# Two fused graph-attention layers: layer 0's probabilities turned in 32x32 blocks by VectorE and SBUF-to-SBUF transfers, all engine orders rewritten

**Trace summary.** How to read it: one execution, slowest core, us unless ns; L and a number is a source line. 1 busy time by engine, 2 the same in 40 slices (tenths; PEclk the granted TensorE clock), 3 DMA queues, 4 the chain that set the end, 5 groups by cost and what they waited for, 6 DMA issues and landing times.

```text
span 2466.3 us, 40779 instructions
## 1 busy us (share of the span) xinstructions
PE 2425.6 (98%) x14544; PEld 2003.8 (81%) x14544; DVE 1777.0 (72%) x5600; ACT 1278.4 (52%) x3602; POOL 774.0 (31%) x1022
## 2 busy tenths in 40 slices
PE   7999999999999999999999999999999999999995
PEld 5888888888888888888888888888888888888884
DVE  4667777767777777777677777687777777776766
ACT  4455445555455555455554455554555554555542
POOL 0133223332323332333332233323233323234322
PEclk9999999999999999999999999999999999999998
DMA  5010111110111101111101111101111111111000
GB/s 197 31 56 22 56 48 47 54 50 29 56 48 44 56 30 48 48 56 44 56 22 56 48 54 46 56 23 56 48 44 56 35 44 52 52 43 57 27 14 26
DMA packets 63179, 119.36 MB, mean 48 GB/s; under 512 B 6272, under 2 KB 22784, under 8 KB 58752
## 3 DMA queue, kind: packets, MB, share of 16 engines
q1 hardware_dynamic: 62976, 116.75, 13.5%
HBM read 83.17 MB, written 33.55 MB: 47 GB/s over the span
## 4 chain that ended last, share of the span: by engine, by line
PE 96%; DVE 1%; SPq 1%; ACT 1%; DMA 0%; issue 0%; POOL 0%; DVEq 0%
PE bank L199 25%; PE bank L201 24%; PE bank L200 24%; PE bank L383 6%; PE bank L404 5%; PE bank L540 5%; PE bank L393 5%; PE bank L319 1%; PE bank L502 1%; PE bank L584 1%; DVE x1n L935 0%; DMA x1n<-in_wkT 0%; ACT probs L680 0%; PE bank L341 0%; PE bank L329 0%
## 5 line engine op out<-in xcount | busy, mean ns | idle before, releaser
L1122 POOL TENSOR_TENSOR probs<-probs,rcp 128x512 f32<-128x512 f32 x256 | 297.3, 1182 | 1105.5 <-DVE rcp L887 1105.5
L680 ACT ACTIVATE probs<-probs,nmax 128x128 f32<-128x128 f32 x1024 | 397.0, 389 | 144.2 <-DVE nmax L877 144.2
L935 DVE STREAM_TRANSPOSE x1n<-x1T 32x512 f32<-32x512 f32 x512 | 359.6, 702 | 8.1 <-DMA out<-x1n 1.6
L877 DVE CUSTOM_DVE_ANT_0 probs<-bank,bias 128x128 f32<-128x128 f32 x1024 | 226.9, 286 | 40.0 <-issue 40.0
L857 DVE TENSOR_TENSOR v_sb<-bank,bv_b 128x512 f32<-128x512 f32 x128 | 87.8, 687 | 229.6 <-PE bank L404 172.9
L706 ACT ACTIVATE g_sb<-bank,consts 128x512 f32<-128x512 f32 x128 | 88.1, 688 | 309.8 <-PE bank L201 308.0
L199 PE MATMUL bank<-x_hi,wk_hi 128*128 128x512 f32 x512 | 209.2, 409 | 8.6 <-DVE x_lo L818 8.6
L199 PE MATMUL bank<-wv_hi,x_hi 128*128 128x512 f32 x512 | 208.6, 407 | 0.4 <-DVE wv_lo L843 0.4
L199 PE MATMUL bank<-x_hi,wm_hi 128*128 128x512 f32 x512 | 204.9, 400 | 3.0 <-DVE x1n L1000 2.4
L199 PE MATMUL bank<-wc_hi,x_hi 128*128 128x512 f32 x512 | 203.5, 397 | 0.0
L199 PE MATMUL bank<-x_hi,wq_hi 128*128 128x512 f32 x512 | 202.7, 396 | 0.0
(11 more groups left out here) (133 smaller groups left out, 5650.7 us busy)
## 6 DMA issues: line engine op xcount, KB each, us to landing
out<-x1n SPq DMA_DIRECT2D x128, 256.0 KB, 2.0
xn<-in_x SPq DMA_DIRECT2D x126, 256.0 KB, 5.0
xT_land<-in_xT SPq DMA_DIRECT2D x31, 1024.0 KB, 5.5
adj_sb<-in_adj SPq DMA_DIRECT2D x32, 256.0 KB, 2.9
v_sb<-in_wk SPq DMA_DIRECT2D x4, 256.0 KB, 5.1
xT_land<-in_xT SPq DMA_DIRECT2D x4, 256.0 KB, 6.1
xT_land<-in_wq SPq DMA_DIRECT2D x4, 256.0 KB, 7.8
probsT<-in_wv SPq DMA_DIRECT2D x4, 256.0 KB, 6.0
```

The source lines that it names most:

```text
L680: op = nc.scalar.activation(probs[:, k, :], probs[:, k, :], ACT.Exp, bias=nmax[:, k:k + 1], scale=-1.0, accum_out=sums[:, k:k + 1])
L877: op = nc.vector.tensor_tensor_reduce(out=probs[:, k, :], in0=bank[4 + h][:, (k % HALF) * P:(k % HALF + 1) * P], in1=bias0[:, k % HALF, :] ...
L935: op = nc.vector.transpose(x1n[b * BLK:(b + 1) * BLK, :, :] .rearrange("p g (c a s) -> p a c g s", c=C, a=P // BLK)[:, a, :, :, :], x1T[a ...
L1122: nc.gpsimd.tensor_tensor(probs[:, half, :], probs[:, half, :], rcp[:, half].unsqueeze(2).to_broadcast([P, HALF, P]), ALU.mult)\
```

**Timings so far.**

| what | value |
|---|---|
| time, median of 3 runs (lowest to highest) | 2469.9 us (2468.51 to 2470.04) |
| the profiled execution: its time, its span | 2468.04 us, 2466.3 us |
| granted TensorE clock, share of full speed | 0.995 |
| busy: TensorE matmul | 2425.6 us (98%), 14544 instructions |
| busy: VectorE | 1777.0 us (72%), 5600 instructions |
| busy: ScalarE | 1278.4 us (52%), 3602 instructions |
| busy: GpSimd | 774.0 us (31%), 1022 instructions |
| DMA | 63179 packets, 119.36 MB, mean 48 GB/s |
| chain of waits that ended last | TensorE 96%, VectorE 1%, ScalarE 1% |

**Task.**

```python
# layer 0: 8 heads of 64; x is (128, 128, 512), adjacency (128, 128, 128)
Q = (x @ W_q + b_q).reshape(B, N, H, hd)
K = (x @ W_k + b_k).reshape(B, N, H, hd)
V = (x @ W_v + b_v).reshape(B, N, H, hd)
scores = jnp.einsum('bihd,bjhd->bhij', Q, K) / jnp.sqrt(jnp.float32(hd))
soul_bias = (x @ w_g[:D])[:, :, None] + (x @ w_g[D:])[:, None, :] + b_g
scores = scores + (soul_bias + jnp.log(adjacency + EPS))[:, None, :, :]
attn = jax.nn.softmax(scores, axis=-1)
x1 = jnp.einsum('bhij,bjhd->bihd', attn, V).reshape(B, N, D) + x
# layer 1: one head of 512
q = x1 @ Wq + bq
k = x1 @ Wk + bk
scores = jnp.where(mask, -1e+18, jnp.einsum('bod,bid->boi', q, k) / denom)
attn = jnp.where(mask, 0.0, jax.nn.softmax(scores, axis=2))   # mask: adjacency == 0
y = x1 + jnp.einsum('boi,bie->boe', attn, x1) @ Wc
out = layernorm(y) * gamma + beta
```

**Modification.** The transposes of the probabilities leave TensorE. For each head pair VectorE turns every 32x32 block in place (`turned`), and 16 transfers of 32 partitions x 1 KB, issued by the sync engine's queue, put the blocks where they belong in `probsT`. ScalarE no longer copies `probsT`; it takes the copy of V out of PSUM from VectorE (V's bias is added later, in the sum with x). The low part of the next x goes from VectorE to GpSimd. `pv` of pairs 2 and 3, contexts 2 and 3 and the stores move to the following step, banks are dealt out anew, and each engine's order is rewritten.

```diff
+            def move_probs(t, c):
+                sp.wait_ge(s["dve_t"], nth("dve_t", t, c))
+                if c >= 2:
+                    sp.wait_ge(s["pe_pv"], nth("pe_pv", t, c - 2))
+                elif t > 0:
+                    sp.wait_ge(s["pe_pv"], nth("pe_pv", t - 1, c + 2))
+                for a in range(P // BLK):
+                    for b in range(P // BLK):
+                        sp.dma_start(probsT[c % 2][b * BLK:(b + 1) * BLK, a, :, :],
+                                     turned[a * BLK:(a + 1) * BLK, b, :, :]).then_inc(s_pt[c], 16)
...
# TensorE
-            def turn(t, c):
-                for h in range(2):
-                    pe.wait_ge(s["pool_p"], nth("pool_p", t, 2 * c + h))
-                    for k in range(HALF):
-                        mm = nc.tensor.transpose(bank[6 + h][:, k * P:(k + 1) * P],
-                                                 probs[:, h * HALF + k, :], ident[:, :])
-                    mm.then_inc(s["pe_t"], 1)
-            def pv(t, c, b):
-                pe.wait_ge(s["act_pt"], nth("act_pt", t, 2 * c + 1))
+            def pv(t, c):
+                pe.wait_ge(s_pt[c], 16 * PT_MOVES * (t + 1))
...
+                if w >= 0:                      # w = t - 2
+                    pe.wait_ge(s["dve_y"], nth("dve_y", w, 3))
+                else:
+                    pe.wait_ge(s["act_k"], nth("act_k", 0, 3))
+                project_k(t, 0)                 # writes bank 1
+                if w >= 0:
+                    context_rest(w)
...
+                pv(t, 0)
+                scores(t, 2)
+                yw(0)
+                yw(1)
+                project_k(t, 3)
+                pe.wait_ge(s["dve_sa"], nth("dve_sa", u))
+                turn_attention(u, False)
+                project_q(t, 3)
+                pe.wait_ge(s["dve_pv"], nth("dve_pv", t, 0))
+                pv(t, 1)
+                scores(t, 3)
+                pe.wait_ge(s["dve_tp"], nth("dve_tp", u))
+                context(u, 0)
+                context(u, 1)
+                yw(2)
+                yw(3)                           # writes bank 1: y_bank = (2, 3, 0, 1)[g]
...
# ScalarE
-            def turned(t, c):
-                for h in range(2):
-                    act.wait_ge(s["pe_t"], nth("pe_t", t, 2 * c + h))
-                    nc.scalar.activation(probsT[c % 2][:, h * HALF:(h + 1) * HALF, :]
-                                         .rearrange("p a b -> p (a b)"),
-                                         bank[6 + h][:, :], ACT.Copy).then_inc(s["act_pt"], 1)
+            def v_out(t, g):
+                act.wait_ge(s["pe_v"], nth("pe_v", t, g))
+                nc.scalar.activation(v_sb[:, g, :], bank[2 + g % 2][:, :], ACT.Copy).then_inc(s["act_v"], 1)
...
+                y_out(u, 2, False)
+                exps(t, 3, 0)
+                y_out(u, 3, False)
+                exps(t, 3, 1)
...
# VectorE
-            def v_out(t, g):
-                dve.wait_ge(s["pe_v"], nth("pe_v", t, g))
-                nc.vector.tensor_tensor(v_sb[:, g, :], bank[2 + g % 2][:, :], bv_b[:, :], ALU.add)\
-                  .then_inc(s["dve_v"], 1)
+            def turn(t, c):
+                dve.wait_ge(s["pool_p"], nth("pool_p", t, 2 * c + 1))
+                if c > 0:
+                    dve.wait_ge(s_pt[c - 1], 16 * PT_MOVES * (t + 1))
+                elif t > 0:
+                    dve.wait_ge(s_pt[C - 1], 16 * PT_MOVES * t)
+                nc.vector.transpose(turned[:, :, :, :],
+                                    probs[:, :, :].rearrange("p k (b r) -> p b k r", b=P // BLK))\
+                  .then_inc(s["dve_t"], 1)
...
+                if it.nxt:
+                    next_gate(t + 1, 3)
+                y_low(u, 2, False)
+                residual1(u, 0)
+                y_low(u, 3, False)
+                residual1(u, 1)
+                recips(t, 3)
...
# GpSimd
+            def next_x_low(t):
+                for c in range(C):
+                    pool.wait_ge(s["act_x"], nth("act_x", t + 1, c))
+                    nc.gpsimd.tensor_tensor(x_lo[:, c, :], xT_land[(t + 1) % 2][:, c, :],
+                                            x_hi[:, c, :].bitcast(f32), ALU.subtract).then_inc(s["pool_x"], 1)
```

More of the change, by code:

```diff
@@ L174, in sa_bank @@
         def sa_bank(last):
-            return bank[6 if last else 0]
+            return bank[6 if last else 7]
         def y_bank(g, last):
-            return bank[((4, 2, 3, 0) if last else (2, 3, 0, 1))[g]]
+            return bank[((4, 5, 2, 3) if last else (2, 3, 0, 1))[g]]
         def y_split(g, last):
@@ L184, in tp_bank, with pv_bank @@
         def tp_bank(last):
-            return bank[1 if last else 5]
+            return bank[1 if last else 7]
         def ctx_bank(g, last):
-            return bank[(7, 5, 6, 4)[g] if last else 2 + g % 2]
+            return bank[((7, 6, 0, 4) if last else (2, 3, 6, 3))[g]]
+        def pv_bank(c):
+            return bank[7 if c == C - 1 else 6]
         def hi_lo(out_ap, st, mv):
@@ L298, in body @@
                         load_xn(t + 1, g)
[L299 to L304, removed]
+                    if it.l1:
+                        sp.wait_ge(s["dve_pv"], nth("dve_pv", u, 3))
+                        load_xT(t + 1, 1 - it.par)
+                if w >= 0:
+                    store_rows(2)
+                    store_rows(3)
+                if it.l0:
+                    move_probs(t, 0)
+                    move_probs(t, 1)
+                    if it.l1 and it.nxt:
+                        sp.wait_ge(s["dve_mask"], nth("dve_mask", u))
+                        load_adj(t + 1, 1 - it.par)
+                    if not it.l1:
+                        sp.wait_ge(s_m, C + 1)
+                        sp.dma_start(beta_b[:, :], beta.to_broadcast([P, D])).then_inc(s_beta, 16)
+                    move_probs(t, 2)
+                if last:
+                    for g in (1, 2, 0, 3):
+                        if g == 0:
+                            sp.wait_ge(s["pool_out"], nth("pool_out", u, g))
+                        else:
+                            sp.wait_ge(s_last, 2 * g)
+                        store(u, g)
             iterations(sp, body)
@@ L359, in project_q, with project_v, gate_rows @@
                 mm.then_inc(s["pe_q"], 1)
[L361 to L366, removed]
+            def project_v(t, g):
                 if g >= 2:
-                    pe.wait_ge(s["dve_v"], nth("dve_v", t, g - 2))
+                    pe.wait_ge(s["act_v"], nth("act_v", t, g - 2))
                 hi_lo(bank[2 + g % 2][:, :], act_rows(x_hi, x_lo, g), w_rows("v")).then_inc(s["pe_v"], 1)
+            def gate_rows(t):
+                pe.wait_ge(s["dve_a"], nth("dve_a", t, 3))
+                for g in range(GG):
+                    mm = nc.tensor.transpose(bank[7][:, g * P:(g + 1) * P],
+                                             c_c[:, g:g + 1].to_broadcast([P, P]), ident[:, :])
+                mm.then_inc(s["pe_cb"], 1)
             def scores(t, c):
@@ new lines, in pair_scores @@
+            def pair_scores(u, c, last):
+                pe.wait_ge(s["act_g"], nth("act_g", u, c))
+                for g in range(GG):
+                    cols_g = slice(g * P, (g + 1) * P)
+                    mm = nc.tensor.matmul(sa_bank(last)[:, cols_g], g_sb[c % 2][:, cols_g],
+                                          x1T[:, c, cols_g], start=(c == 0 and g == 0),
+                                          stop=(c == C - 1), skip_group_check=True)
+                mm.then_inc(s["pe_sa"], 1)
@@ L409, in layer1_alone, with turn_attention @@
+            def turn_attention(u, last):
+                pe.wait_ge(s["dve_att1"], nth("dve_att1", u))
+                for g in range(GG):
+                    mm = nc.tensor.transpose(tp_bank(last)[:, g * P:(g + 1) * P], att1[:, g, :], ident[:, :])
+                mm.then_inc(s["pe_tp"], 1)
             def layer1_alone(u):
+                w = u - 1
                 def part(out_bank, st, mv, d):
@@ L442, in layer1_alone @@
                     g_part(c, 2)
[L443 to L449, removed]
                 pe.wait_ge(s["dve_x1"], nth("dve_x1", u, 3))
                 for c in range(C):
[L452 to L461, removed]
-                    if y == GG - 1:
[L464 to L469, removed]
+                    g_part(c, 3).then_inc(s["pe_g"], 1)
+                for c in range(C):
+                    pair_scores(u, c, True)
+                for y in range(2):
+                    y_part(y, 2)
+                    y_part(y, 3).then_inc(s["pe_y"], 1)
+                for y in range(2, GG):
+                    pe.wait_ge(s["act_g"], nth("act_g", u, y - 2))
+                    if y == GG - 1:
+                        pe.wait_ge(s["act_g"], nth("act_g", u, 3))
+                        turn_attention(u, True)
                     for d in range(C):
@@ L474, in layer1_alone, with first_step @@
                 for g in range(GG):
```

(328 more changed lines are left out.)

680 lines of the change are left out of this document (196 added, 484 removed).

**Estimate beforehand.** TensorE was taken to bound the kernel: 4.2 us a step of transposes removed less 2.0 us of boundary wait gives 2.2 us, times 31 about 70 us, so 2400 us; predicted 2402 us, between 2370 and 2440.

**Effect.** Change in run time: -2.5%.

| what | before | after |
|---|---|---|
| time, median (lowest to highest), 4 runs each | 2469.97 us (2468.51 to 2470.1) | 2408.25 us (2407.9 to 2409.21) |
| ratio, 95% interval | | 0.9752 (0.9735 to 0.9769) |
| span of the profiled execution | 2466.3 us | 2406.7 us |

The account below looks back on a forecast made before the run.

Parts of the forecast that it names:

- What bounds the kernel: Whole kernel: TensorE bounds it, busy for 98% of the span and holding 96% of the chain of waits.
- The transposes removed: TensorE's row: 1024 transposes, busy for 135.4 us, 4.2 us a step, all of it on the path.
- The wait given back at the boundary: Step end, `yw(3)` then `project_k(t, 0)` in bank 1: ScalarE copy and VectorE pass exposed, about 2 us, 60 us in 30 steps.
- The fear that VectorE would still be in the residual of another tile: Step boundary: the exposed wait is perhaps 3 us where VectorE is still in `residual1(u, 0)`.
- The sum: Per step 4.2 - 2.0 = 2.2 us gained, times 31 about 70 us, so 2400 us.
- The first and last steps: Both ends of the run: taken as even, to 10 us either way.
- The step of the old kernel: Kernel before: a steady step is about 75.2 us, read from layer 1's row terms over two steps.
- VectorE's turn: VectorE, each pair: block transpose of 1024 elements a partition estimated at 1.4 us, 5.6 us a step; load stays near 55 us.
- The transfers were said to be hidden: Sync queue: sixteen issues at most 5.4 us, with landing 7 to 8 us from turn to `pv`, hidden.
- The distance: New order, between turn and `pv`: 10 us or more in every pair.
- The strongest way to the other side: VectorE falls behind through single `probs` buffer; TensorE waits over 4.2 us a step, about 2510 us at 5.5; slower 0.10.

**Why the prediction was right, and which term was mis-sized.**

The prediction was 2402 us, with a range of 2370 to 2440 us; measured were 2408.25 us against 2469.97 us before. The main cause of the gain is that TensorE, which bounds this kernel, lost 1024 transposes, worth 3.68 us in each steady step of 74.77 us together with shorter matmuls beside them. The main cause that it isn't nearly twice as large is one wait at each step boundary: with that wait alone taken out of the changed kernel, by starting a step with the Q projection instead of the K projection, it took 2357.78 us, 50.5 us less.

- *What bounds the kernel.* TensorE, 98% busy before. Confirmed: with as many transposes put back on TensorE, and VectorE's turns and the transfers kept, the changed kernel took 2531.78 us, 123.5 us more.
- *The transposes removed were put at 4.2 us a step, their busy time of 135.4 us.* This is the mis-sized term. In steady steps it was 3.68 us (74.77 us a step before; 71.09 us in the kernel that has neither the transposes nor the boundary wait), and the transposes themselves, from the start of a group to the start of what follows, are 3.34 us of it; 0.34 us came from shorter neighbours in the new order, which the prediction had not looked at. Busy time also counts the tail of a group's last matmul, which lies under the matmul that follows: one transpose is recorded with 274 ns and counts 132 ns of the group's busy time, but in the timeline of the kernel before a group of eight holds the queue for 0.79 to 0.89 us, 0.10 to 0.11 us for one. The Trainium skill describes this in "TensorE: Matmul & The Clock Gate", section "Step-by-step: what each phase is for": the drain of one matmul overlaps the fill of the next, so a stream runs at a shorter pace than a single one's latency; this trace agrees, with 274 ns recorded and 0.11 us from start to start.
- *The wait given back at the boundary was put at about 2 us a step.* Right in place and mechanism: the last product of a step and the first projection of the next write the same PSUM bank. The trace has a ScalarE copy of 0.61 us and a VectorE pass of 0.70 us one behind the other with TensorE still, and taking the wait out brought 1.68 us for each of 30 boundaries. The fear that VectorE would still be in the residual of another tile did not come true: in the step whose timeline was read it had been idle for 0.3 us when ScalarE's copy ended.
- *The sum.* Forecast 4.2 - 2.0 = 2.2 us a step; measured 1.94 us (74.77 to 72.83 us a step), which is 3.68 less the 1.74 us that a steady step lost when the wait was taken out. Both terms were too large, one by 0.5 and one by 0.3 us, and that the errors partly cancelled was luck. The first and last steps, taken as even to 10 us, brought about 3 us: 59.6 us of span less 56.3 us in the 29 steady steps. The step of the old kernel was put at 75.2 us and is 74.77; the sum does not use it.
- *VectorE's turn was put at 1.4 us and its load at 55 us a step.* 1.24 us, and its total went from 1777.0 to 1756.1 us, as the copies of V and the low parts of x left it. The Trainium skill's page "VectorE: DVE Perf Modes", section "The three transpose paths", says that VectorE turns 32x32 blocks independently and not a whole 128x128 matrix; that is why this kernel has sixteen transfers behind each turn. The section's table has 311 ns for one 128x128 matrix in bf16; here eight in float32 took 1.24 us, 155 ns each, and the measurement decides.
- *The transfers were said to be hidden, with at most 5.4 us of issue a pair.* Hidden they are: without them the kernel took 2408.15 us. The size was wrong: one issue holds the sync engine's queue for 0.59 us and not for the 0.338 us of a store before, so 9.5 us a pair and 11.4 us with the last landing of 1.9 us, where 7 to 8 us were allowed. The distance was said to be 10 us or more, and 10 us would not have hidden them. It was enough because the shortest, in pair 3, was 15.7 us in a steady step and 12.7 us in the first: pair 3 had 1.4 to 4.8 us left over.
- *The strongest way to the other side*, VectorE falling behind by over 4.2 us a step, did not occur: it waited for TensorE's scores (133.8 us in 62 waits), and in the steady steps TensorE waited for it at the boundary, and elsewhere once, for 0.2 us.

When three of every four transposes were left out of the kernel before, in its old order, it took 2397.37 us, 95 ns for each one left out where the timeline shows 108. The difference stands at one place of each step, where TensorE began to wait for GpSimd's probabilities: 0.33 us lost, 31 times. So at that place the old order had no lead to spare. How much of the gain it would have kept without any transposes was not measured.

**What to carry to other kernels.**

Price work taken off a pipelined TensorE by the distance from start to start in the timeline, not by busy time: here 0.11 us against 0.13 us for each transpose. When an order is rewritten, look where a bank's last writer in one step and its first writer in the next stand back to back: the eviction between them is exposed in full, and beginning the step in another bank whose reader is done was worth 50.5 us here, nearly as much as the whole change. Many small transfers can be free when the buffer is used late enough, but count each one's time in the issuing queue, which was longer here than for a larger store, and hold the sum against the shortest distance from writer to reader.

**What the runs showed of the hardware.**

- A transfer of 32 KB from 32 partitions to 32 partitions of SBUF held the sync engine's queue for 0.59 us at the median, where a store of 256 KB to HBM had held it for 0.333 us before the change and held it for 0.432 us among these transfers. In the kernel without the transfers the store's issue was at 0.344 us again. Why a small transfer is longer to issue was not tried.
- The same group of eight transposes held TensorE's queue for 0.79, 0.79, 0.87 and 0.89 us in the four places of one step of the kernel before. Eight transposes of a constant, put ahead of the products with V in the changed one, held it for 0.96 to 1.03 us. What sets the difference was not tried.
- 67 MB of SBUF-to-SBUF traffic, with which the queue's share of the 16 DMA engines is 25.7% and without which it is 15.1%, changed the time by 0.1 us.
